# Gated cross-attention block: the first three batches in another order, with batch 0's two first chunks one behind the other

## The edit

- `load_cols` may load one half; the loads of batch 1's columns now stand ahead of weight chunk 0, batch 1's context between chunk 0's halves, and batch 1's x ahead of chunk 1.
- Batch 1's weighted product goes to bank 1 instead of bank 3.
- TensorE: `first_chunk(0, 1)` follows `first_chunk(0, 0)`, with `early_weighted(1)` and `early_y(1, 3)` behind both. `sum_means(1)` moves into batch 0's chunk 1, whose steps wait for two slices of the weights at a time. `transposes(1, (0, 1))` moves ahead of the last three steps of tile 1's chunk 2. `ctx_rows(2)` moves ahead of the Gram product of batch 2, and `first_chunk(1, 1)` ahead of `sum_means(2)`.
- ScalarE, VectorE and GpSimd take their work of the first batches in another order; GpSimd takes over the low part of w_m from VectorE.

```diff
@@ v_bank
-            at = bank[0] if is_batch(b, 0) else bank[3]
+            at = bank[0 if is_batch(b, 0) else 1 if is_batch(b, 1) else 3]
@@ SyncE
+            load_cols(1, (0,))
             sp.dma_start(w_g[:, :, :], ...)
             sp.dma_start(gn_wb[:, :, :], gn_cols).then_inc(gn_loaded, 16)
+            load_cols(1, (1,))
             load_half(0, 0)
-            load_cols(1)
+            for t in range(T):
+                load_ctx(1, t)
             load_half(0, 1)
             for t in range(T):
-                load_ctx(1, t)
-            for h in range(2):
-                load_half(1, h)
-            for t in range(T):
                 load_x(1, t)
-            for h in range(2):
-                load_half(2, h)
+            for n in (1, 2):
+                for h in range(2):
+                    load_half(n, h)
@@ GpSimd
             rstd_x(0)
+            pool.wait_ge(wm_hi, 1)
+            nc.gpsimd.tensor_tensor(w_m[1][:, :, :], w_m_full[:, :, :], w_m[0][:, :, :].bitcast(F32),
+                                    ALU.subtract).then_inc(wm_ready, 1)
             half_low(0, 0)
             half_low(0, 1, 1)
             rstd_group(0)
             half_low(0, 1, KH - 1, 1)
-            half_low(1, 0)
+            half_low(1, 0, 2)
             rstd_x(1)
+            half_low(1, 0, 2, 2)
             rstd_x1(0)
@@ ScalarE
-            act.wait_ge(small_loaded, 16)
-            nc.scalar.activation(tg[:, :], gates[:, :], ACT.Tanh).then_inc(tanh_done, 1)
             act.wait_ge(ident_ready, 1)
             for t in range(T):
                 ctx_sum(0, t, fin[:, :])
                 ctx_column(0, t)
+            act.wait_ge(small_loaded, 16)
+            nc.scalar.activation(tg[:, :], gates[:, :], ACT.Tanh).then_inc(tanh_done, 1)
             y_copy(0, 0)
             scale_s(0, 0)
+            y_copy(0, 1)
             scale_s(0, 1)
-            y_copy(0, 1)
-            half_high(0, 0)
             y_copy(0, 2)
+            y_copy(0, 3)
             act.wait_ge(wm_copied, 1)
             nc.scalar.activation(w_m[0][:, :, :], w_m_full[:, :, :], ACT.Copy).then_inc(wm_hi, 1)
-            y_copy(0, 3)
-            half_high(0, 1)
             act.wait_ge(wp_loaded, 16)
             nc.scalar.activation(w_p[0][:, :, :], w_p_raw[:, :, :], ACT.Copy).then_inc(wp_hi, 1)
+            half_high(0, 0)
             for t in range(T):
                 ctx_sum(1, t, fin[:, :])
                 ctx_column(1, t)
+            half_high(0, 1)
             x1_center(0, 0)
-            half_high(1, 0)
             xt_high(0, 0)
             xt_high(0, 1)
             x1_center(0, 1)
-            half_high(1, 1)
+            half_high(1, 0)
             xt_high(0, 2)
             xt_high(0, 3)
+            half_high(1, 1)
+            scale_s(1, 0)
+            scale_s(1, 1)
             y_copy(1, 0)
             y_copy(1, 1)
-            scale_s(1, 0)
-            scale_s(1, 1)
             y_copy(1, 2)
             half_high(2, 0)
+            exps(0, 0)
+            half_high(2, 1)
             y_copy(1, 3)
-            half_high(2, 1)
-            exps(0, 0)
...
+            hct_high(0, 1)
             x1_center(1, 0)
-            hct_high(0, 1)
@@ VectorE
             dve.wait_ge(tanh_done, 1)
-            sum_inputs(0, 0)
...
             group_means(0)
-            dve.wait_ge(wm_hi, 1)
-            nc.vector.tensor_tensor(w_m[1][:, :, :], w_m_full[:, :, :], w_m[0][:, :, :].bitcast(F32),
-                                    ALU.subtract).then_inc(wm_ready, 1)
+            sum_inputs(0, 0)
             group_var(0)
+            sum_inputs(0, 1)
             group_scalars(0)
...
             y_stat(1, 0)
+            fin_scalars(0)
+            gate(0, 0)
...
             sum_inputs(1, 1)
+            residual_early(0, 0)
             hct_low(0, 0)
             group_var(1)
             gate(0, 1)
-            residual_early(0)
+            residual_early(0, 1)
             group_scalars(1)
...
             xd_low(2, 0)
+            xt_low(1, 0)
+            xt_low(1, 1)
             xd_low(2, 1)
             cd_low_early(2, 0)
             cd_low_early(2, 1)
-            xt_low(1, 0)
-            xt_low(1, 1)
@@ TensorE, rest_chunks
+                    dst = rest_bank[t][n - 1][:, 0:WIDTH[n]]
                     if t == 0 and is_batch(b, 0):
-                        pe.wait_ge(chunk_split[n], KD)
-                    ffn_chunk(b, t, rest_bank[t][n - 1][:, 0:WIDTH[n]], n)
+                        for k in range(0, KD, 2):
+                            pe.wait_ge(chunk_split[n], k + 2)
+                            if (n, k) == (1, KD // 2):
+                                sum_means(b + 1)
+                            ffn_chunk(b, t, dst, n, range(k, k + 2))
+                    elif t == 1 and is_batch(b, 0) and n == 2:
+                        ffn_chunk(b, t, dst, n, range(0, KD - 3))
+                        transposes(b + 1, (0, 1))
+                        ffn_chunk(b, t, dst, n, range(KD - 3, KD))
+                    else:
+                        ffn_chunk(b, t, dst, n)
@@ TensorE, order
             first_chunk(0, 0)
+            pe.wait_ge(s_scaled_ready, count(T, 1, T))
+            first_chunk(0, 1)
             early_weighted(1)
             early_y(1, 3)
-            pe.wait_ge(att_part, count(T, 1, T))
-            first_chunk(0, 1)
-            sum_means(1)
...
             rest(0, 1, True)
-            transposes(1, (0, 1))
             first_chunk(1, 0)
+            pe.wait_ge(banks_read, banks_read_by(0, 1))
+            ctx_rows(2)
             next_gram(2)
             transposes(1, (2, 3))
-            pe.wait_ge(banks_read, banks_read_by(0, 1))
-            ctx_rows(2)
...
             y_pair(2, 2)
+            pe.wait_ge(att_part, count(T, 2, T))
+            first_chunk(1, 1)
             sum_means(2)
-            first_chunk(1, 1)
             step_end(2)
```

More of the change, by code:

```diff
@@ L393, in quarters, with load_cols @@
                 return tile[:, kh(h), :].rearrange("p (q k) c -> p q (k c)", q=2)
-            def load_cols(b):
+            def load_cols(b, halves=(0, 1)):
                 if not is_batch(b, 1):
                     sp.wait_ge(s_done, count(T, b, 0))
-                for h in range(2):
+                for h in halves:
                     sp.dma_start(quarters(cd_raw, h), half_of(ctx_cols, b, h)).then_inc(cd_loaded[h], 16)
@@ L831, in xd_low, with residual_early @@
                                         ALU.subtract).then_inc(xd_lo_ready, 1)
-            def residual_early(b):
+            def residual_early(b, t):
                 dve.wait_ge(tf_bias_ready, 1)
-                for t in range(T):
-                    nc.vector.tensor_tensor(resid[:, t, :], x1[:, t, :], tf_bias[:, :], ALU.add)\
-                        .then_inc(resid_ready, 1)
+                nc.vector.tensor_tensor(resid[:, t, :], x1[:, t, :], tf_bias[:, :], ALU.add)\
+                    .then_inc(resid_ready, 1)
             def cd_low_early(b, h):
@@ L1018, in _ @@
                 x_scalars(0, t)
-            dve.wait_ge(tanh_done, 1)
-            sum_inputs(0, 0)
             x_shifts(0)
@@ L1023, in _ @@
             center_s(0, 1)
-            sum_inputs(0, 1)
-            for n in range(PAIRS):
-                y_stat(0, n)
+            y_stat(0, 0)
+            y_stat(0, 1)
+            dve.wait_ge(tanh_done, 1)
             dve.wait_ge(gn_loaded, 16)
@@ L1029, in _ @@
                 .then_inc(gn_tg_ready, 1)
+            y_stat(0, 2)
             dve.wait_ge(wg_loaded, 16)
@@ L1032, in _ @@
             att_sum(0, 1)
+            y_stat(0, 3)
             y_means(0)
@@ L1053, in _ @@
             y_stat(1, 0)
+            fin_scalars(0)
+            gate(0, 0)
+            y_stat(1, 1)
+            y_stat(1, 2)
             att_sum(1, 0)
             att_sum(1, 1)
-            for n in range(1, PAIRS):
-                y_stat(1, n)
+            y_stat(1, 3)
             y_means(1)
-            fin_scalars(0)
-            gate(0, 0)
             group_means(1)
             sum_inputs(1, 1)
+            residual_early(0, 0)
             hct_low(0, 0)
@@ L1065, in _ @@
             gate(0, 1)
-            residual_early(0)
+            residual_early(0, 1)
             group_scalars(1)
-            new_residual(1)
+            x1_sum(1, 0)
+            group_shift(1)
+            x1_stat(1, 0)
             hct_low(0, 1)
+            x1_sum(1, 1)
+            x1_stat(1, 1)
             xd_low(2, 0)
+            xt_low(1, 0)
+            xt_low(1, 1)
             xd_low(2, 1)
@@ L1160, in _, with product @@
         def _(pe):
-            def product(dst, weights, w_at, moving, m_at, steps):
-                for k in range(steps):
+            def product(dst, weights, w_at, moving, m_at, steps, part=None):
+                for k in part or range(steps):
                     for a, c in PARTS:
@@ L1253, in transposes, with ffn_chunk @@
                     last.then_inc(xt_done, 1)
-            def ffn_chunk(b, t, dst, n):
```

(3 more changed lines are left out.)

## What the kernel has to compute

```python
def xattn(inp_q, inp_k, inp_v):                 # q: layernorm(x); k, v: ctx;  (8, 256, 1024)
    t = einsum('oc,bcd->bod', Wt, inp_v)
    p = einsum('oc,bcd->bod', Wp, inp_q)
    g = einsum('oc,bcd->bod', Wg, inp_k)
    att = sum over each of 8 groups of p * g    # one number per batch and group
    y = Wz (grouped, 32 x 32) applied to att * t
    return group_norm(y) * gn_w + gn_b + inp_v

def ffn(x):                                     # 8 experts of rank 16, top 2
    combine = top-2 softmax of x @ W_router.T, normed
    h = einsum('nd,erd->ner', x, A_stack) * combine
    return x @ W_base.T + b_base + einsum('ner,eor->no', h, B_stack) * 2

x = x + tanh(g_xattn) * xattn(layernorm(x), ctx, ctx)
x = x + tanh(g_ffn) * ffn(layernorm(x))
```

## The kernel as it stood

| what | value |
|---|---|
| median of 3 runs | 377.32 us (376.17 to 378.21) |
| the profiled execution's own time | 375.2 us |
| its span | 373.4 us |
| TensorE matmul busy | 362.4 us (97%) |
| VectorE, ScalarE, GpSimd busy | 241.2, 170.4, 176.0 us |
| granted TensorE clock | 1.0 of full speed in all slices |
| data moved, first five slices of 9.3 us | 263, 381, 391, 384, 390 GB/s |
| TensorE busy of 10 us, from 20, 30, 70, 90 us on | 8.19, 9.64, 7.74, 8.09 us |

### Profiler output for the unedited kernel

How to read it: one execution, slowest core, us unless ns; L and a number is a source line. 1 busy time by engine, 2 the same in 40 slices (tenths; PEclk the granted TensorE clock), 3 DMA queues, 4 the chain that set the end, 5 groups by cost and what they waited for, 6 DMA issues and landing times.

```text
span 373.4 us, 6245 instructions
## 1 busy us (share of the span) xinstructions
PE 362.4 (97%) x2146; PEld 341.9 (92%) x2146; DVE 241.2 (65%) x723; ACT 170.4 (46%) x283; POOL 176.0 (47%) x113
## 2 busy tenths in 40 slices
PE   8989999979899999999999999999999999999996
PEld 7656889978799999999999989999999999999996
DVE  1387987995587667776576766766677765563401
ACT  1447968424645466435645259144564351044030
POOL 0055896059414854178523685048541782032510
PEclk9999999999999999999999999999999999999999
DMA  8999903314704181314603173131812110001102
GB/s 263 381 391 384 390 29 112 114 57 147 248 22 150 46 293 57 108 63 140 253 0 112 56 253 140 52 116 38 301 54 98 70 55 4 0 2 56 58 0 112
DMA packets 20866, 48.80 MB, mean 131 GB/s; under 512 B 2160, under 2 KB 6384, under 8 KB 20848
## 3 DMA queue, kind: packets, MB, share of 16 engines
q1 hardware_dynamic: 20528, 48.54, 36.8%
q10 hardware_dynamic: 320, 0.03, 0.1%
HBM read 40.18 MB, written 8.39 MB: 130 GB/s over the span
## 4 chain that ended last, share of the span: by engine, by line
PE 82%; DVE 7%; SPq 4%; DMA 3%; ACT 2%; issue 1%; POOL 0%; DVEq 0%
PE bank L1165 62%; PE bank L1175 9%; PE bank L1281 5%; PE bank L1251 3%; DMA w_ext_raw<-in_w_ext_t 3%; SPq L399 1%; DVE x L930 1%; DVE x_stats L936 1%; DVE resid L836 1%; ACT w_ext_hi L661 1%; PE bank L1221 1%; DVE xt_lo L950 1%; DVE cd_lo L841 1%; DVE xd_lo L830 1%; ACT y L621 1%
## 5 line engine op out<-in xcount | busy, mean ns | idle before, releaser
L1165 PE MATMUL bank<-w_ext_hi,xt_hi 128*128 128x384 f32 (+1 forms) x384 | 132.1, 344 | 2.4 <-DVE xt_lo L950 2.3
L1165 PE MATMUL bank<-w_ext_lo,xt_hi 128*128 128x384 f32 (+1 forms) x384 | 129.3, 337 | 0.0
L1165 PE MATMUL bank<-w_ext_hi,xt_lo 128*128 128x384 f32 (+1 forms) x384 | 129.2, 336 | 0.0
L1165 PEld LDWEIGHTS bank<-w_ext_hi,xt_hi 128*128 128x128 f32 x384 | 72.3, 188 | 3.5 <-DVE xt_lo L950 2.5
L1165 PEld LDWEIGHTS bank<-w_ext_hi,xt_lo 128*128 128x128 f32 x384 | 72.2, 188 | 0.4 <-issue 0.2
L1165 PEld LDWEIGHTS bank<-w_ext_lo,xt_hi 128*128 128x128 f32 x384 | 72.1, 188 | 0.0
L503 POOL TENSOR_TENSOR fin<-fin,resid 128x1024 f32<-128x1024 f32 x15 | 35.9, 2393 | 33.3 <-ACT fin L647 19.8
L647 ACT ACTIVATE fin<-bank,fin_shift,fin_scale 128x384 f32<-128x384 f32 (+1 forms) x45 | 25.4, 634 | 35.9 <-PE bank L1281 30.2
L480 POOL TENSOR_TENSOR cd_lo<-cd_raw,cd_hi 128x1024 fp32r<-128x1024 f32 x10 | 23.8, 2400 | 22.5 <-ACT cd_hi L591 22.5
L497 POOL TENSOR_TENSOR resid<-x,tf_bias 128x1024 f32<-128x1024 f32 x14 | 33.3, 2404 | 0.6
L621 ACT ACTIVATE y<-x,x_neg_mean 128x1024 f32<-128x1024 f32 x16 | 18.5, 1156 | 32.8 <-DVE x_var L943 32.1
(11 more groups left out here) (140 smaller groups left out, 694.4 us busy)
## 6 DMA issues: line engine op xcount, KB each, us to landing
out<-fin SPq DMA_DIRECT2D x15, 512.0 KB, 2.8
cd_raw<-in_ctx_cols SPq DMA_DIRECT2D x14, 512.0 KB, 6.7
xd_raw<-in_x_cols SPq DMA_DIRECT2D x14, 512.0 KB, 7.5
cs_raw<-in_ctx SPq DMA_DIRECT2D x14, 512.0 KB, 4.3
x_w<-in_x SPq DMA_DIRECT2D x14, 512.0 KB, 3.3
w_ext_raw<-in_w_ext_t SPq DMA_DIRECT2D x4, 768.0 KB, 13.4
w_ext_raw<-in_w_ext_t SPq DMA_DIRECT2D x2, 784.0 KB, 11.2
cd_first<-in_ctx_cols SPq DMA_DIRECT2D x4, 256.0 KB, 5.0
```

The lines of the kernel that those rows point to most:

```text
L1165: last = nc.tensor.matmul(dst, w_at(weights[a], k), m_at(moving[c], k), start=(k == 0 and (a, c) == PARTS[0]), stop=(k == steps - 1 and (a ...
```

## On the chip

Run time went up by 2.0%.

The changed kernel takes 384.80 us in the median (384.25 to 385.67, 4 runs) against 377.29 us before (376.17 to 378.21, 4 runs): ratio 1.0202, 95% interval 1.0169 to 1.0236. It is slower by 2%. The forecast was 376.6 us, in a range of 373.0 to 379.6 us.

A forecast was written before the change was run, and what follows sets the result against it. The prediction took TensorE, busy for 97% of the span, to bound the kernel. From 377.3 us it took 4.0 for ended waits and added 2.6 for later transposes and 0.7 for GpSimd's lag: 376.6 us, range 373.0 to 379.6.

The forecast's parts named there:

- TensorE bounds the kernel and its work stays the same: Whole kernel: TensorE is busy for 97% of the span and gets no product more and none less.
- 4.0 us go with the waits for batch 1's low parts (xt_lo) and batch 2's row_sums: TensorE's waits of 2.3 us for xt_lo and 1.7 us at batch 2's group sum end, together 4.0 us.
- The first transposes of batch 0 come 2.6 us later, by the chain load, high part, power, residual: Chunk 0's second half loads behind 1.05 MB more, delaying g_rstd, batch 0's residual and centring, then the transposes: 2.6 us.
- The idle there costs only its length: Ahead of batch 0's transposes: time moves only by what TensorE waits for in the first 100 us; 2.6 us added.
- 1.8 us of small waits before 30 us: TensorE's 1.8 us of idle that go between 20 and 30 us are only waited out at batch 0's transposes.
- GpSimd's lag on b_up costs 0.7 us: GpSimd's low part of b_up ends near 66.2 us, TensorE wants it at 64.8: up to 1.4 us, half taken, 0.7.
- Nothing else on TensorE's path: The sum held only the 4.0 us of ended waits, 2.6 us for the transposes and 0.7 us for GpSimd's lag.
- The slower way that I named: Chunk 0 lands 1.5 us later still, full 1.4 us GpSimd lag, chunk 2's last slices 1 us late: near 379.9 us.

## Afterwards

### Why the prediction missed by 8.2 us

The kernel got slower because TensorE, which bounds it, stands still twice for over 5 us in the changed order, and is given half its clock behind either wait. The main cause is the second of these waits: the change moved `ctx_rows(2)`, a few small products that write batch 2's context sums into a bank that batch 0 still holds, ahead of batch 2's Gram product, and there TensorE idled 5.7 us and lost 2.3 us more at half clock, 8.0 us in the trace. Taking out one cause at a time, with everything else of the change kept: `ctx_rows(2)` put back behind the Gram product takes 384.80 us to 379.5 us, GpSimd's power for batch 0's group norm moved ahead of its weight slices takes it to 380.2 us, and both together to 373.3 us, 1.1% under the kernel before (0.9886, interval 0.9843 to 0.9928). The rest of the reordering together with an earlier power is thus a gain. How much of it is the reordering's is open, because the power stood behind the slices before the change as well: it waited only 0.9 us there, but no run has the kernel before with the power first.

Step by step:

- **TensorE bounds the kernel and its work stays the same.** Right: 2146 products in both.
- **4.0 us go with the waits for batch 1's low parts (xt_lo) and batch 2's row_sums.** Right: 2.3 became 0.2 us, 1.7 became nothing. The first gain is fragile: 1.1 to 1.2 us of that wait stood in three of the variants of the changed kernel.
- **The first transposes of batch 0 come 2.6 us later, by the chain load, high part, power, residual.** Right in path and nearly in size: 39.41 us instead of 36.41 us, as the second half of chunk 0 landed 3.0 us later. With the old order of the loads the transposes started at 37.9 us, behind a half that landed at 28.9 us. What I didn't see is that the power need not be on this chain: its input was ready at 27.4 us and was taken up at 33.5 us, only because GpSimd's program has five slices of the late chunk ahead of it. With the power ahead of them the transposes start at 34.8 us.
- **The idle there costs only its length.** This followed from "the time can only move by what TensorE waits for", and was wrong. TensorE idled 5.6 us, the granted clock fell to 0.50, and the transposes, context sums and y product up to the next chunk took 5.85 us instead of 4.23 us: 1.6 us more. Of the 1.8 us of small waits before 30 us I said they would be waited out here; they were, and made this idle longer. A shorter one was not safe either: with the loads in their old order TensorE idled 2.3 us there, and the granted clock was 0.50 from 40 to 42 us. The same holds behind the second idle, where the work that took 6.8 us took 9.2 us: 2.3 us. The Trainium skill's page "TensorE: Matmul & The Clock Gate", section "What's actually happening", has the array's clock passed at half rate after idling and at full rate once busy; the trace agrees, at 0.50 and 1.00.
- **GpSimd's lag on b_up costs 0.7 us.** It cost nothing: the low part ended at 67.04 us and TensorE, late itself, wanted it at 67.34 us. When TensorE was made early, the wait appeared, 1.0 us.
- **Nothing else on TensorE's path.** This is the step that failed most. The list of what the change moves had `ctx_rows(2)` with its wait for the banks ahead of the Gram product, and I put no price on it. Before the change the wait stood behind the Gram product and the transposes, 6.6 us of work that need no bank of batch 0's second tile, and so wasn't among the waits of the trace at all. Moved in front of that work, it showed in full: 5.7 us, with 2.3 us of half clock behind it. What it waits for is a long detour: VectorE's low parts of batch 2's context, done at 83.1 us, GpSimd's addition (2.4 us), the store through the only output buffer (2.6 us), ScalarE's reading of the banks (1.7 us). With that addition freed from VectorE's low parts and TensorE's order left as changed, this wait was gone too. The same move in the kernel before made no difference (0.9993, interval 0.9963 to 1.0022): there GpSimd's addition starts at 75.6 us and the banks are free at 82.4 us, while TensorE is through with the product ahead at 81.3 us. The change both pulled the wait forward and pushed the chain back by 7.6 us, to 83.1 us: VectorE is 4.3 us later at batch 1's group norm (68.49 instead of 64.24 us), and from there to the end of cd_lo, the low parts, it needs 3.3 us more, with two xt_lo of batch 1 now ahead of them (1.3 us, and a wait of 0.6 us for ScalarE), another wait of 0.6 us for ScalarE, and a sum of x1 that took 2.0 instead of 1.3 us.
- Two smaller ones were not seen: batch 1's last y product (`early_y(1, 3)`) now stands right ahead of a product that needs its copy (0.7 us), and the low part of batch 3's context (cs_lo) is late by 0.8 us, where no such wait was listed before.

As a sum over the traces: 3.0 (transposes later) + 1.6 (half clock) + 0.7 (copy of y) - 2.1 (xt_lo) - 0.2 + 5.7 (idle at `ctx_rows(2)`) + 2.3 (half clock) - 2.4 (group sum of batch 2 and small waits) + 0.8 (cs_lo) + 0.2 = 9.6 us of span, where I had -4.0 + 2.6 + 0.7 = -0.7 us: the 10.3 us between them are 8.0 for `ctx_rows`, 1.6 for the clock behind the first idle, 1.5 for the two small waits, 0.4 more in the chain and 0.2 not traced, less 0.7 for b_up and less 0.7 since the gains were 4.7 instead of 4.0 us. The median is off by 8.2 us and not by 10.3, because my base was mixed: I read the waits from an execution of 375.2 us at full clock and took them from a median of 377.3 us.

The slower way that I named (the load landing 1.5 us later still, the full lag of GpSimd, late slices of chunk 2, together 379.9 us) was not what happened either: the load landed 0.3 us later than the 2.7 us reckoned, and the lag cost nothing. The range ended at 379.6 us because it held no term for a wait that was not yet visible.

### What to carry to other kernels

A wait that costs nothing in the trace before is not free to move: for each wait that a reorder pulls forward, find when its event comes in the trace and subtract when the engine will be there; do it for every one, most of all for those that the list of waits doesn't show. Small operations on a critical chain (here a power of 0.7 us on two columns) belong ahead of the bulk work of their engine, as bulk work that depends on loads will hold them when the loads move. And price an idle of TensorE by its length plus what the work behind it loses at half clock, 1.6 and 2.3 us in this kernel.

### What the runs showed of the hardware

- Half clock can follow idles much shorter than 5 us. In the kernel before with only `ctx_rows(2)` moved, an idle of 2.26 us behind 1 us of transposes was followed by a granted clock of 0.66 from 77 to 82 us; in the kernel before, the same idle (2.26 us, from 74.5 us) was followed by 1.00. The kernel before takes either course: of its 32 executions beside the experiments 17 had a mean clock of 0.995 (median 376.9 us), 8 had 0.991 (378.6 us), 2 had 0.994, and 5 had 0.999 or 1.0 (374.35 to 376.3 us). The changed kernel with both edits, where no wait of TensorE listed behind its first 10 us is longer than 1.0 us, had 0.999 or 1.0 in all four.
- Additions and subtractions on VectorE and GpSimd take longer where they overlap: resid on VectorE (128x1024) took 1.22, 2.04 and 3.42 us in three places of these traces, the two long ones beside GpSimd's subtractions; the low part of b_up on GpSimd took 2.38 or 3.38 us. Beside the resid of 1.22 us GpSimd's low part of w_p took 2.06 us, where it took 1.30 us with no such work beside it. The Trainium skill's page "SBUF — State Buffer", section "Who interferes with whom", has a VectorE instruction with two inputs in SBUF contend with a GpSimd instruction that reads SBUF; these durations agree with it, but no run here separates it from other causes. With `ctx_rows(2)` alone put back, the 3.42 us stood on the way to xt_lo, which is part of why that edit gave 5.3 us where 8.0 were expected.
